# Wide attention's values projected during the first expert layer, stored, and loaded back

### What does this kernel compute?

```python
# x: (16, 128, 128), context = ctx_1024: (16, 128, 128); H = 16 heads of DH = 64, INNER = 1024
Q = x_normed @ Wq                       # 128 x 1024 for each element
K = context @ Wk                        # 128 x 1024
V = context @ Wv                        # 128 x 1024
scores = Q_h @ K_h.T * DH ** -0.5       # for each head, 128 x 128
out = softmax(scores) @ V_h             # for each head, 128 x 64
x = x + concat(out) @ Wo
```

### Which lines change?

The values of all 16 elements are projected in `M0`, from the context that lies in `ctx_all`, as plain float32 products: between the turns of experts 4 to 6 for the first three elements, the others after expert 7. ScalarE takes the low half of each element's columns, VectorE the high half, into one of four buffers, and SyncE stores each element (512 KB) to `v_ahead` in HBM. SyncE's tile loads come behind these stores in its program. In wide attention SyncE loads `v_wide` from there, one element per iteration, into two buffers. The split of Wv into two parts on GpSimd goes, and GpSimd's tables now wait until the first half of attention has its last shift. ScalarE's bias tables (`b2_spread`) are made between the experts' evictions. (`k_ahead` is declared and not used.)

```diff
@@ pool_phase
             pool.wait_ge(L["vec"], 16 * (len(vec_loads) - N_FIRST))
-            nc.gpsimd.tensor_copy(x1_v_hi[:, :], x1_v[:, :]).then_inc(L["const"], 1)
-            pool.wait_ge(L["const"], CONSTS + 1)
-            nc.gpsimd.tensor_tensor(x1_v_lo[:, :], x1_v[:, :], x1_v_hi[:, :], ALU.subtract).then_inc(L["const"], 1)
+            pool.wait_ge(A["shift"], NCA)
             pool_routing()
@@ sp_wide
             after_previous(sp, N_WIDE)
+
+            for k in range(KEEP):
+                sp.wait_ge(VA_KEPT[k], 16 * (NB // KEEP) + V_PAST)
 
             def load(b, p):
                 if later(b, 2):
...
                 if later(b, 1):
                     sp.wait_ge(W["ctx"], 16 * b)
                 sp.dma_start(ctx_rows[p][:, :], a["ctx_1024"][b, :, :]).then_inc(W["ctx"], 16)
+                if later(b, 2):
+                    sp.wait_ge(W["av_ps"], 2 * (b - 1))
+                    take(sp, L["passed"])
+                if later(b, 1):
+                    sp.wait_ge(W["v"], 16 * b)
+                sp.dma_start(v_wide[p][:, :], v_ahead[b, :, :]).then_inc(W["v"], 16)
@@ pe_wide
-                if there(i + 2):
-                    b = i + 2
-                    pe.wait_ge(W["ctx_low"], b + 1)
-                    for half in range(2):
-                        pe.wait_ge(W["through"], G * b + half + 3)
-                        cols_v = slice(512 * half, 512 * half + 512)
-                        nc.tensor.matmul(bank[:, 4 + half, :], ctxT_hi[p0][:, :], x1_v_hi[:, cols_v], start=True, stop=False)
-                        nc.tensor.matmul(bank[:, 4 + half, :], ctxT_hi[p0][:, :], x1_v_lo[:, cols_v], start=False, stop=False)
-                        nc.tensor.matmul(bank[:, 4 + half, :], ctxT_lo[p0][:, :], x1_v_hi[:, cols_v], start=False,
-                                         stop=True).then_inc(W["v_ps"], 1)
@@ act_wide
-                    nc.scalar.activation(ctxT_hi[p1][:, :], quarters(6)[:, 1, :], ACT.Copy)
                     nc.scalar.activation(bothT[p1][:, :, :], quarters(6)[:, 0:2, :], ACT.Copy).then_inc(W["both"], 1)
-
-                if there(i + 2):
-                    b = i + 2
-                    for half in range(2):
-                        act.wait_ge(W["v_ps"], 2 * b + half + 1)
-                        nc.scalar.activation(v_wide[p0][:, 512 * half:512 * half + 512], bank[:, 4 + half, :],
-                                             ACT.Copy).then_inc(W["v"], 1)
@@ dve_wide
-                if there(i + 2):
-                    b = i + 2
-                    dve.wait_ge(W["both"], b + 1)
-                    nc.vector.tensor_tensor(ctxT_lo[p0][:, :], bothT[p0][:, 1, :], ctxT_hi[p0][:, :], ALU.subtract).then_inc(W["ctx_low"], 1)
@@ pe_mixture
+            def turn_context(b):
+                if b >= 2:
+                    pe.wait_ge(VA["turned"], b - 1 + V_PAST)
+                nc.tensor.transpose(bank[:, 6 + b % 2, 0:P], ctx_all[:, b, :], ident[:, :]).then_inc(VA["turned_ps"], 1)
+
+            def value_columns(b):
+                if b + 1 < NB:
+                    turn_context(b + 1)
+                pe.wait_ge(VA["turned"], b + 1 + V_PAST)
+                for half, taken in enumerate((VA["low"], VA["high"])):
+                    if b:
+                        pe.wait_ge(taken, b + V_PAST)
+                    nc.tensor.matmul(bank[:, 4 + half, :], v_ctxT[b % 2][:, :], x1_v[:, 512 * half:512 * half + 512],
+                                     start=True, stop=True).then_inc(VA["ps"], 1)
+
             if s.layer == 0:
-                for e in range(2, E):
+                for e in range(2, 4):
                     turn(e)
+                pe.wait_ge(s["slot"], 1 + s.past["slot"])
+                turn_context(0)
+                for e in range(4, E):
+                    turn(e)
+                    if e < E - 1:
+                        value_columns(e - 4)
+                for b in range(E - 5, NB):
+                    value_columns(b)
+                pe.wait_ge(VA["turned"], NB + V_PAST)
@@ sp_mixture
+        def keep_values(sp, b):
+            sp.wait_ge(VA["low"], b + 1 + V_PAST)
+            sp.wait_ge(VA["high"], b + 1 + V_PAST)
+            sp.dma_start(v_ahead[b, :, :], v_keep[b % KEEP][:, :]).then_inc(VA_KEPT[b % KEEP], 16)
...
+                    if e == E - 1:
+                        keep_values(sp, 0)
                     sp.dma_start(w1_rows[e % 2][:, :, :], a["L0_ffn_fc1_w"][e, :, :].rearrange("(c q) d -> q c d", q=P)).then_inc(arrived, 16)
...
+            if s.layer == 0:
+                for b in range(1, NB):
+                    keep_values(sp, b)
             sp.wait_ge(s["placed"], 16 * TOP * NB + s.past["placed"])
@@ act_mixture
+            def values_low(b):
+                if b + 1 < NB:
+                    context_taken(b + 1)
+                act.wait_ge(VA["ps"], 2 * b + 1 + V_PAST)
+                if b >= KEEP:
+                    act.wait_ge(VA_KEPT[b % KEEP], 16 * (b // KEEP) + V_PAST)
+                nc.scalar.activation(v_keep[b % KEEP][:, 0:512], bank[:, 4, :], ACT.Copy).then_inc(VA["low"], 1)
...
                 for e in range(E):
                     take_rows(e)
+                    spread(2 * e)
+                    spread(2 * e + 1)
+                    if e == 3:
+                        context_taken(0)
+                    elif 4 <= e < E - 1:
+                        values_low(e - 4)
+                for b in range(E - 5, NB):
+                    values_low(b)
@@ dve_mixture
+            if s.layer == 0:
+                for b in range(NB):
+                    dve.wait_ge(VA["ps"], 2 * b + 2 + V_PAST)
+                    if b >= KEEP:
+                        dve.wait_ge(VA_KEPT[b % KEEP], 16 * (b // KEEP) + V_PAST)
+                    V.tensor_copy(v_keep[b % KEEP][:, 512:1024], bank[:, 5, :]).then_inc(VA["high"], 1)
```

More of the change, by code:

```diff
@@ L162, in decoder @@
         x1_v = sb("x1_v", [P, WB * P])
-        x1_v_hi = sb("x1_v_hi", [P, WB * P], F32R)
-        x1_v_lo = sb("x1_v_lo", [P, WB * P], F32R)
         x1_o = sb("x1_o", [P, WB, P])
@@ L190, in decoder @@
         slots_out = [nc.dram_tensor(f"slots_out{l}", [TOP * NB * P + TILES * P, P], F32, kind="Internal").ap() for l in range(2)]
+        k_ahead = nc.dram_tensor("k_ahead", [NB, P, WB * P], F32, kind="Internal").ap()
+        v_ahead = nc.dram_tensor("v_ahead", [NB, P, WB * P], F32, kind="Internal").ap()
         f_stats = sb("f_stats", [P, CH, 6])
@@ L305, in pool_routing @@
             pool = nc.gpsimd
-            made = [1] * (CONSTS + 2)
+            made = [1] * CONSTS
             def make(instruction):
@@ L340, in decoder @@
         FIRST_CONSTS = 4
-        ALL_CONSTS = 50
+        ALL_CONSTS = 48
         CONSTS = 18
@@ L469, in decoder @@
         mergedT = [hb(f"mergedT{p}", [P, P]) for p in range(2)]
-        ctxT_hi = [hb(f"ctxT_hi{p}", [P, P], F32R) for p in range(2)]
-        ctxT_lo = [hb(f"ctxT_lo{p}", [P, P], F32R) for p in range(2)]
         v_wide = [hb(f"v_wide{p}", [P, WB * P]) for p in range(2)]
@@ L1266, in dve_linear @@
             skewed(dve, iteration, *LINEAR)
-        W = sems("wide", """ctx ctx_low stat rstd normed both_ps both through_ps through score_ps shifted probs sums clean
-                            turn_ps probsT av_ps wideT v_ps v out_ps done chain sum_chain stat_chain pool_chain""")
+        W = sems("wide", """ctx v stat rstd normed both_ps both through_ps through score_ps shifted probs sums clean
+                            turn_ps probsT av_ps wideT out_ps done chain sum_chain stat_chain pool_chain""")
         WIDE = (-3, 3, 13, 15)
@@ L1297, in pe_wide @@
             after_previous(pe, N_WIDE)
-            pe.wait_ge(L["const"], CONSTS + 2)
             def iteration(i, par):
@@ L1322, in iteration @@
                         elif not isinstance(b, int) or b + 1 < NB:
-                            pe.wait_ge(W["v"], 2 * (b + 1) + g + 1)
+                            pe.wait_ge(W["through"], G * (b + 1) + g + 3)
                         for j in range(HG):
@@ L1329, in iteration @@
                     for half in range(2):
-                        pe.wait_ge(W["v"], 2 * b + half + 1)
+                        if half == 0:
+                            pe.wait_ge(W["v"], 16 * (b + 1))
                         pe.wait_ge(W["probsT"], G * b + 2 * half + 2)
@@ L1351, in iteration @@
                         elif b >= 1:
-                            pe.wait_ge(W["v"], 2 * (b - 1) + g + 1)
+                            pe.wait_ge(W["through"], G * (b - 1) + g + 3)
                         for j in range(HG):
@@ L1442, in iteration @@
                         act.wait_ge(W["through_ps"], G * (b - 1))
-                        act.wait_ge(W["v_ps"], 2 * (b - 1))
-                    nc.scalar.activation(ctxT_hi[p1][:, :], quarters(6)[:, 1, :], ACT.Copy)
                     nc.scalar.activation(bothT[p1][:, :, :], quarters(6)[:, 0:2, :], ACT.Copy).then_inc(W["both"], 1)
-                if there(i + 2):
```

(34 more changed lines are left out.)

### What did one profiled run look like?

How to read it: one execution, slowest core, us unless ns; L and a number is a source line. 1 busy time by engine, 2 the same in 40 slices (tenths; PEclk the granted TensorE clock), 3 DMA queues, 4 the chain that set the end, 5 groups by cost and what they waited for, 6 DMA issues and landing times.

```text
span 993.6 us, 20991 instructions
## 1 busy us (share of the span) xinstructions
PE 759.1 (76%) x7085; PEld 630.0 (63%) x7085; DVE 567.1 (57%) x1586; ACT 519.0 (52%) x1357; POOL 415.7 (42%) x605
## 2 busy tenths in 40 slices
PE   4756999999999684399838779999999972069950
PEld 3544677777777472299815568888888861069940
DVE  3865566777765350066447757766776665026545
ACT  2433677776665243277614446666666643046632
POOL 3264445555543217645512123333333333754533
PEclk9977899999999555599959989999999985579975
DMA  6104000000000033231120000000000042141122
GB/s 186 49 0 210 1 2 2 3 2 2 1 3 1 1 119 107 71 97 39 36 84 1 0 15 7 4 7 5 5 3 3 1 125 67 54 120 43 36 91 60
DMA packets 42402, 41.36 MB, mean 42 GB/s; under 512 B 4503, under 2 KB 36845, under 8 KB 42061
## 3 DMA queue, kind: packets, MB, share of 16 engines
q1 hardware_dynamic: 36908, 25.44, 8.8%
q0 software_dynamic: 4544, 9.38, 2.9%
q10 hardware_dynamic: 864, 5.45, 1.3%
HBM read 24.65 MB, written 15.61 MB: 41 GB/s over the span
## 4 chain that ended last, share of the span: by engine, by line
PE 64%; DVE 12%; issue 9%; POOL 6%; ACT 4%; DMA 4%; SPq 0%; DVEq 0%; POOLq 0%; ACTq 0%
PE bank L1705 7%; PE bank L1715 7%; PE bank L1355 6%; PE bank L811 5%; PE bank L799 5%; PE bank L848 3%; PE bank L1338 3%; POOL slots_in L1845 3%; PE bank L1372 3%; PE bank L1325 2%; PE bank L1312 2%; PE bank L795 2%; PE bank L886 1%; DVE probs L1501 1%; PE bank L1636 1%
## 5 line engine op out<-in xcount | busy, mean ns | idle before, releaser
L1475 POOL TENSOR_TENSOR probs<-probs,den 128x512 f32<-128x512 f32 x64 | 65.7, 1040 | 147.2 <-DVE den L1512 147.2
L983 POOL TENSOR_SCALAR_AFFINE_SELECT probs<-probs 128x512 f32<-128x512 f32 x128 | 79.6, 635 | 104.3 <-ACT probs L898 103.4
L1858 POOL DMA_INDIRECT slots_out<-tile_y,tile_rows x78 | 77.8, 998 | 81.8 <-DVE tile_y L2056 78.9
L1025 DVE TENSOR_REDUCE peakw<-bank 128x4 f32<-128x512 f32 x128 | 82.4, 686 | 50.7 <-PE bank L799 50.4
L898 ACT ACTIVATE probs<-bank 128x512 f32<-128x512 f32 x128 | 73.0, 598 | 72.6 <-PE bank L811 72.6
L1815 ACT ACTIVATE hidden<-bank,w 128x128 f32<-128x128 f32 x312 | 89.0, 369 | 39.7 <-DVE w L2050 35.9
L2043 DVE COPY w<-experts 128x512 f32 x78 | 33.5, 430 | 116.2 <-PE bank L1705 78.0
L1705 PE MATMUL bank<-tileT,w 128*128 128x128 f32 x624 | 86.2, 283 | 0.5 <-ACT tileT L1807 0.5
L1845 POOL DMA_INDIRECT slots_in<-m_rows,slot x64 | 61.7, 964 | 53.1 <-DVE slot L2005 34.2
L1715 PE MATMUL bank<-w,hidden 128*128 128x128 f32 x624 | 82.8, 277 | 0.0
L1705 PEld LDWEIGHTS bank<-tileT,w 128*128 128x128 f32 x624 | 79.1, 199 | 2.6 <-issue 1.3
(11 more groups left out here) (344 smaller groups left out, 1880.1 us busy)
## 6 DMA issues: line engine op xcount, KB each, us to landing
slots_in<-spare ACTq DMA_DIRECT2D x2, 2535.0 KB, 11.3
tile_rows<-slots_in SPq DMA_DIRECT2D x8, 520.0 KB
w_rows<-in_L_ffn_fc_w SPq DMA_DIRECT2D x16, 256.0 KB, 3.2
pairs<-slots_out SPq DMA_DIRECT2D x16, 256.0 KB, 3.4
experts<-in_L_ffn_W SPq DMA_DIRECT2D x16, 256.0 KB, 5.4
slots_out<-tile_y,tile_rows POOLq DMA_INDIRECT x78
slots_in<-m_rows,slot POOLq DMA_INDIRECT x64, 2.3
ctx_rows<-in_ctx SPq DMA_DIRECT2D x16, 64.0 KB, 1.8
```

Source lines behind the costliest of these rows:

```text
L983: nc.gpsimd.affine_select(out=pr, in_=pr, compare_op=ALU.is_ge, fill=0.0, base=0, pattern=[[0, HG], [1, P]], channel_multiplier=-1).then_i ...
L1025: nc.vector.tensor_reduce(spread[:, :, g, 0:2], quarters(g % 2).rearrange("p (v j) k -> p v j k", v=2), AX.X, ALU.max).then_inc(NS["peaks" ...
L1475: nc.gpsimd.tensor_tensor(probs[p1][:, hs, :], probs[p1][:, hs, :], den[p1][:, hs].unsqueeze(2).to_broadcast([P, HG, P]), ALU.mult).then_i ...
L1858: nc.gpsimd.indirect_dma_start(slots_out[s.layer], bass.IndirectOffsetOnAxis(tile_rows[:, t, P:P + 1].bitcast(U32), 0), tile_y[t % SEND][: ...
```

### What were the times without the change?

| What | Before |
|---|---|
| Median of 3 runs | 996.31 us (994.98 to 997.55) |
| Profiled execution: time, span of the profile | 995.37 us, 993.6 us |
| Busy share: PE, PEld, DVE, ACT, POOL | 76%, 63%, 57%, 52%, 42% |
| Chain that ended last | PE 64%, DVE 12%, issue 9%, POOL 6%, ACT 4%, DMA 4% |
| Scatter of rows, POOL L1845, 64 issues | 61.7 us busy, 964 ns each |
| Moved by DMA | 41.36 MB; HBM read 24.65 MB, written 15.61 MB |

### Did it help?

The edit saved 1.4% of the run time.

The changed kernel takes 982.9 us (median of 4 runs, 981.69 to 985.78) where the kernel before takes 996.93 us (median of 4). The ratio is 0.9863, 95% interval 0.9832 to 0.9893: 1.4% less, a change that is small but clear of the noise.

The account below looks back on a forecast made before the run. TensorE was taken to set the pace in wide attention, which keeps about 15.5 us of the 22 us removed; the first expert layer adds 2 us: 996.3 - 15.5 + 2 = 983 us, range 972 to 996.

Parts of the forecast that it names:

- The products removed: Wide attention: taking the value products, 1.39 us for each of 16 elements, out of TensorE's loop removes 22 us.
- The late context: Wide attention: context load behind the 512 KB value load makes TensorE wait 0.4 us in 13 iterations, 1.5 us in prologue.
- Other engines: Wide attention: ScalarE's two evictions of the values and VectorE's subtraction leave; no wait for these engines was counted.
- The first expert layer: Values move to where TensorE idles 22.99 us for the scatter; net plus 2 us.
- The clock: First expert layer: continuous work should lift TensorE's clock, so values take about 16 x 1.8 us.
- The strongest way to a slower kernel: First expert layer: clock stays low, values take 61 us, tiles start 27 us late, ending near 1008 us; slower 0.10.
- The end of the values: First expert layer: 16 x 1.8 us and some 6 us at the lower clock end near 414 us, about when tiles begin.
- The store ahead of the tile load: First expert layer: the last value store stands ahead of the tile load, plus 4 us.
- The slow start of the tiles: First expert layer: some 2 us of slow start in the tiles is saved.
- GpSimd's tables: Pool's tables lie off the chain: no effect on the time.

### Why the prediction came out where it did

The main cause of the measured outcome is wide attention's shorter loop. The value products stood without a gap on TensorE's chain, 1.39 us for each of 16 elements, and the change took them out. Wide attention took 234.24 us before and 220.56 us after; all else together came out equal (759.4 us before and after). With the value work left out of the first expert layer, and the values loaded in wide attention from a place where they lay ready, the kernel took 980.14 us against 996.74 us for the kernel before, and all but wide attention 759.8 us. The forecast of 983 us met the measured 982.9 us in part by luck: wide attention saved 1.8 us less than forecast, the first expert layer cost some 2 us less, and the two cancelled each other.

**The products removed, 22 us.** This term was right. With nothing in the way an iteration takes 12.68 us, 1.40 us less than the 14.08 us of the shortest ones before.

**The late context, forecast at 0.4 us in 13 iterations and 1.5 us in the prologue, 6.5 us in all.** The mechanism was right, and the sum nearly so, but not its parts. The prediction saw that the context load would stand behind the 512 KB load of the values and land after the projections. With the context loaded an iteration ahead, an iteration took 12.81 us instead of 13.35 us, and wide attention 6.9 us less; with the context merely moved ahead of the value load, wide attention was 6.8 us shorter. So the late context costs 0.54 us in each of 12 iterations, 6.5 us, and about 0.4 us at the start. One row was read too low: the 3.14 us taken for 512 KB are those of the second of two weight loads from its own issue (376.58 us); from the first one's issue (376.16 us) the pair took 3.56 us, and the value load took 3.6 us at the median. The context landed 2.9 us after its issue at the median behind the value load, and 1.8 us when it stood ahead of it; behind it, it landed 0.2 us after the value load in each iteration of the loop. The Trainium skill, "DMA: Bandwidth & Descriptors", section "Two DMAs through the same engine are not ordered", says that descriptors of one queue start in order within a DMA engine, and its section "Queues, rings and completion order" that a semaphore's increment lands only after all earlier writes of that engine; the 0.2 us agree with both.

**Other engines, forecast at nothing.** This was a term left out, of about 1.6 us: with the context out of the way, wide attention was 20.6 us shorter than before and not 22.2 us. TensorE waits in each iteration for ScalarE's copy of the turned probabilities, before the change too (0.82 to 0.93 us). With less to do, it waited 1.05 to 1.08 us in four of the 12 steady iterations (some 0.5 us in all), 1.19 us instead of 0.82 us once in the prologue, and 1.48 us instead of 0.82 us once near the end. Together with the late context, wide attention saved 13.7 us and not the 15.5 us forecast.

**The first expert layer, forecast at plus 2 us.** It came out near nothing: the first context of wide attention was turned at 574.70 us before and at 574.71 us after, and at 574.89 us in a second execution of the changed kernel. The parts were these.

- The clock: the prediction said that continuous work would lift it, and it did. An element's values took 1.80 us, where two bias products with as many columns had taken 3.78 us, and the granted clock from 395 to 410 us was 1.00 (2.4 GHz), with TensorE at work, where it had been 0.50 (1.2 GHz), with TensorE idle. The Trainium skill, "TensorE: Matmul & The Clock Gate", Part 1, says that the array runs at the lower clock unless activity lifts it, and the trace agrees. The strongest way to a slower kernel, values at 3.8 us each, was thus not taken.
- The end of the values: forecast near 414 us, measured at 409.5 us, and at 407.8 to 408.3 us in three more executions of the same layer. The prediction counted too much time at the lower clock (6 us); two of the 16 elements took 2.55 us, 1.5 us more in all, and the rest some 1.8 us.
- The store ahead of the tile load, forecast at 4 us: too large. From the choice of experts to the first tile product the changed kernel took 53.77 us in one execution and 51.64 us in another, and 51.61 and 50.90 us in the two runs that changed only the order of wide attention's loads, against 50.88 us before: 0 to 2.9 us. With the stores left out and the values still made it was 51.22 us, and the tile load went out 1.4 us after the scatter as before. The large cost showed where the values ended after the last scatter's issue, the small ones where they ended before it.
- The slow start of the tiles, forecast to be saved (2 us): hardly saved. TensorE stood still for 1.8 to 4.4 us ahead of the tiles' first transposes. The first tile's first products took 1.16 us in one execution and 2.07 us in another, against 2.08 us before; the second tile's took 1.71 us on the chain, as before.
- In the first execution 3.4 us were gained ahead of the choice of experts, in code that the change does not touch: the router's two groups of products took 1.96 and 2.89 us instead of 3.42 us each. A second execution of the same kernel had 3.42 us again and the same time in the end. What sets the clock there was not tried.

**GpSimd's tables, forecast at nothing.** No cost shows in the first two traces: at the end of cross attention the same products start at 320.24 us before and 320.44 us after. In five more traces with the tables moved they start at 319.9 to 324.7 us, so a cost of a us or two is not ruled out by a single trace of the kernel before.

### What carries over to other kernels?

Work that stands without a gap on the pacing engine's chain, and that depends on nothing computed in the loop, was worth moving to a stage in which that engine waits, even at the price of a store and a load of 8.4 MB each way. Then look at what shares the queue with the new load: a small transfer that is needed soon and stands behind a large one that is needed late gives back part of the gain (here 6.9 us of 20.6). To swap the two issues was enough to get it back (wide attention 213.73 us against 220.56 us). A forecast that meets the time may still have wrong terms; here only the landmarks of each stage showed them.

### What did the runs show of the hardware that was not expected?

A load of 64 KB that stood behind one of 512 KB in SyncE's queue landed 0.2 us after it (0.18 to 0.21 us) in each of the 13 iterations of wide attention's loop that issue both, whether it was issued 0.7 or 1.0 us behind it; ahead of the 512 KB it landed 1.8 us after its own issue at the median.

The granted clock near the router differs between executions of the same program: the first group of the router's products took 1.96 us in one execution of the changed kernel and 3.42 us in another. And a weight load of 256 KB, issued behind a store of 512 KB and another weight load, took 7.2 us to land, and 4.2 to 5.2 us in three more executions; with no store ahead of it, no such load of this layer took over 4.9 us in any of the traces.
